# Two graph-attention layers on one core: new order lists, and a first round with block-diagonal folds

**Profiler page.** The page is one execution under the profiler, slowest core; times in us unless marked ns, Lnnn a source line. Parts: engine busy times, 40 slices in busy tenths (PEclk is TensorE's granted clock), DMA queues, the critical chain, the costliest instruction groups (busy, mean ns, idle before and its releaser), DMA issues. The chain is left out here.

```text
span 3881.3 us, 101996 instructions
## 1 busy us (share of the span) xinstructions
PE 3702.0 (95%) x31056; PEld 3210.7 (83%) x31056; DVE 2754.0 (71%) x9432; ACT 1708.1 (44%) x5075; POOL 1354.6 (35%) x2071
## 2 busy tenths in 40 slices
PE   7999999999999999999999999999999999999996
PEld 5888888888888888888888888888888888888885
DVE  3677777677777777777777777776777777777775
ACT  2444444444444444444444444444444444444442
POOL 2333333333334333333333333333333343343331
PEclk8999999999999999999999999999999999999998
DMA  3132232222322332332332322322323223323323
GB/s 91 67 109 99 93 106 96 99 98 96 106 98 90 108 103 86 106 107 84 109 104 88 109 102 90 105 97 99 102 95 103 99 89 108 103 88 104 109 83 104
DMA packets 250393, 381.35 MB, mean 98 GB/s; under 512 B 41376, under 2 KB 174016, under 8 KB 250368
## 3 DMA queue, kind: packets, MB, share of 16 engines
q1 hardware_dynamic: 249776, 379.68, 29.0%
q0 software_dynamic: 592, 1.35, 0.2%
HBM read 179.61 MB, written 167.77 MB: 90 GB/s over the span
## 5 line engine op out<-in xcount | busy, mean ns | idle before, releaser
L508 POOL TENSOR_SCALAR prob<-prob,rsum 128x256 f32<-128x256 f32 x512 | 240.2, 481 | 870.8 <-DVE rsum L806 870.8
L593 ACT ACTIVATE att<-att,nmax 128x256 f32<-128x256 f32 x1024 | 508.0, 501 | 10.0 <-DVE nmax L748 10.0
L748 DVE CUSTOM_DVE_ANT_0 att<-bank,mask 128x256 f32<-128x256 f32 x1024 | 385.7, 419 | 62.8 <-DMA scratch<-att 57.0
L941 PE MATMUL bank<-gT,w_k 128*128 128x256 f32 x3072 | 428.3, 289 | 0.5 <-DVE k L829 0.5
L759 DVE SCALAR_TENSOR_TENSOR att<-bank,att 128x256 f32<-128x256 f32 x1024 | 388.7, 416 | 55.2 <-ACT att L593 51.4
L941 PE MATMUL bank<-gT,w_q 128*128 128x256 f32 x3072 | 418.8, 286 | 0.0
L941 PEld LDWEIGHTS bank<-gT,w_q 128*128 128x128 f32 x3072 | 380.4, 189 | 33.7 <-issue 24.6
L941 PEld LDWEIGHTS bank<-gT,w_k 128*128 128x128 f32 x3072 | 380.2, 189 | 27.1 <-issue 25.0
L941 PEld LDWEIGHTS bank<-gT,w_map 128*128 128x128 f32 x3072 | 367.9, 188 | 33.9 <-DVE gT L789 31.4
L941 PE MATMUL bank<-hT,w_qkv 128*128 128x256 f32 x3072 | 387.1, 282 | 7.9 <-DVE hT L789 4.2
L949 PE MATMUL bank<-w_v,gT 128*128 128x512 f32 x1536 | 385.5, 399 | 1.2 <-DVE q L722 1.2
(11 more groups left out here) (134 smaller groups left out, 7175.3 us busy)
## 6 DMA issues: line engine op xcount, KB each, us to landing
scratch<-att SPq DMA_DIRECT2D x256, 512.0 KB, 2.7
uT<-scratch SPq DMA_DIRECT2D x1024, 128.0 KB, 2.9
x_in<-x SPq DMA_DIRECT2D x64, 512.0 KB, 3.9
x_res<-x_mid SPq DMA_DIRECT2D x64, 512.0 KB, 2.9
out<-x_res SPq DMA_DIRECT2D x64, 512.0 KB, 2.8
adj<-adj SPq DMA_DIRECT2D x64, 64.0 KB, 1.9
att<-gcn_map POOLq DMA_DIRECT2D x2, 512.0 KB, 8.9
att<-map_rows SPq DMA_DIRECT2D x1, 1024.0 KB, 5.4
```

What stands on the lines that cost most here:

```text
L508: last = g.tensor_scalar(prob0[:, hd, c, :], prob0[:, hd, c, :], rsum0[:, hd, c:c + 1], 0.0, ALU.mult, ALU.add)
L593: s_.activation(e_sl, e_sl, ACT.Exp, bias=nmax1[:, p, c, e:e + 1], scale=-1.0, accum_out=esum1[:, p, c, e:e + 1]).then_inc(exp1_done, 1)
L748: v_.tensor_tensor_reduce(out=att[:, p % 2, :, e, c, :, :].rearrange("p b j f -> p b (j f)"), in0=in_blocks(score_bank[e][:, c * N:c * N + ...
L941: last = t_.matmul(dst, w(ws, k)[:, t * 128:t * 128 + 128], rhs[:, rs, k, :], start=(k == 0 and i == 0), stop=(k == KT - 1 and i == 2))
```

**Starting point.**

- time, median of three runs: 3888.5 us (3888.38 to 3891.86)
- the profiled execution: 3883.13 us, span 3881.3 us
- mean granted TensorE clock: 0.992
- busy share of the span: PE, PEld, DVE, ACT, POOL: 95%, 83%, 71%, 44%, 35%
- first score of a round to the first score of the next, in the middle: 1000.60 to 1059.20 us
- first score step of all (end of the first round): 117.86 us
- PE busy in 20:40, 40:60, 80:100 us: 16.07, 16.36, 17.53 of 20 us
- granted clock in these three: 0.78, 0.80, 0.74

**Task.**

```python
h = maximum(layernorm(x), 0);  x = x + layer0(h, adj)
h = maximum(layernorm(x), 0);  x = x + layer1(h, adj)

# layer 0
q, k, v = split_heads(x @ Wq), split_heads(x @ Wk), split_heads(x @ Wv)
attn = softmax(where(adj, q k^T * scale, -max))
out = (attn @ v) @ Wo + bo

# layer 1  (sm = adj)
m = embs @ map_w.T + map_b
n = m / norm(m)                       # by head
cos_adj = (n n^T * ~sm > 0.1)
q, k = m @ q_w.T + q_b, m @ k_w.T + k_b
p = softmax(where(sm, -1e10, q k^T / 8)) * keep
adj = cos_adj * p
v = embs @ gcn_map_w.T + gcn_map_b
out = relu((adj @ v) @ gcn_W.T / (adj.sum(-1) + 1))
```

**Patch.** All five order lists are written anew; the steps in them stay the same. In the first round the value folds use a 128x128 block-diagonal gcn_w, with four products of 128 columns in place of eight of 64; gcn_map comes by the hardware queue in one load behind the fourth weight; the bias folds go through their four columns in turn for each piece of the weights, on a bank that a product with zeros has cleared; the second-stage weights are loaded at other points; and the folds stand before other steps.

```diff
     TENSOR = [
-        ("score", 0), "ht0a", "ht0b", ("k", 2), "qk0", "qk1", ("cos", 0), ("score", 1), "s0", "s1", ("q", 2), "qk2", "qk3",
-        ("vv", 0), "pt0", ("cos", 1), ("score", 2), "s2", "s3", ("vv", 1), "pt1", "v0", "pt2", "pt3", ("cos", 2), "av",
-        ("value", 0), ("k", 3), "wo0", ("back", 0), "wo1", ("value", 1), ("q", 3), ("back", 1), ("cos", 3), ("score", 3),
-        "ht1a", "ht1b", ("value", 2), "m0", "m1", "m2", "m3", "q0", ("back", 2), "ss", "k0", "q1", ("value", 3), "rt", "k1",
+        ("score", 0), "ht0a", "ht0b", ("k", 2), "qk0", "qk1", ("q", 2), ("cos", 0), "s0", "s1", ("score", 1), "qk2", "qk3",
+        ("vv", 0), "pt0", ("score", 2), ("cos", 1), "s2", "s3", "v0", "pt1", ("vv", 1), "pt2", "pt3", ("cos", 2), "av",
+        ("value", 0), ("cos", 3), "wo0", "wo1", ("k", 3), ("back", 0), ("q", 3), ("value", 1), "ht1a", "ht1b", ("back", 1),
+        ("score", 3), "m0", "m1", "m2", ("value", 2), "m3", "q0", ("back", 2), "ss", "q1", "k0", ("value", 3), "rt", "k1",
         "bc0", "bc1", ("back", 3)
     ]
     SCALAR = [
-        "ht0a", "ht0b", ("unit", 0), ("k", 2), ("unit", 1), "qk0", ("exp_a", 0), "qk1", ("q", 2), "exp0", ("exp_b", 0), "qk2",
-        "qk3", ("exp_a", 1), "pt0", "exp1", ("exp_b", 1), "exp2", "pt1", "exp3", ("exp_a", 2), "pt2", "pt3", ("exp_b", 2),
-        "av", ("value", 0), ("k", 3), ("value", 1), ("q", 3), "ht1a", "ht1b", ("exp_a", 3), "m0", ("exp_b", 3), "m1", "m2",
-        ("value", 2), "m3", "q0", "k0", "q1", ("value", 3), "k1"
+        "ht0a", "ht0b", ("unit", 0), ("k", 2), "qk0", "qk1", ("q", 2), "exp0", ("unit", 1), ("exp_a", 0), "qk2", ("exp_b", 0),
+        "exp1", "qk3", ("exp_a", 1), "pt0", ("exp_b", 1), "exp2", "exp3", "pt1", "pt2", "pt3", ("exp_a", 2), ("exp_b", 2),
+        "av", ("value", 0), ("q", 3), ("k", 3), ("value", 1), "ht1a", "ht1b", ("exp_a", 3), "m0", ("exp_b", 3), "m1",
+        ("value", 2), "m2", "m3", "q0", "q1", "k0", ("value", 3), "k1"
     ]
     VECTOR = [
-        "ht0a", "ht0b", ("score_a", 0), ("score_b", 0), "qk0", "qk1", ("k", 2), "s0", "s1", ("q", 2), ("cos_a", 0),
-        ("score_a", 1), ("cos_b", 0), ("flip_a", 0), "qk2", "sum0", ("score_b", 1), ("vv", 0), "qk3", ("factor", 0),
-        ("cos_a", 1), ("flip_b", 0), "s2", "sum1", "s3", ("cos_b", 1), "sum2", ("score_a", 2), "sum3", ("vv", 1),
-        ("score_b", 2), "v0", ("flip_a", 1), ("flip_b", 1), ("cos_a", 2), ("cos_b", 2), ("flip_a", 2), ("flip_b", 2), "av",
-        ("back", 0), "wo0", ("k", 3), "wo1", ("factor", 1), ("q", 3), "norm1", ("back", 1), ("factor", 2), ("score_a", 3),
-        "ht1a", "ht1b", ("cos_a", 3), ("score_b", 3), ("cos_b", 3), ("flip_a", 3), ("flip_b", 3), "stats0", ("back", 2), "q0",
-        "ss", "norm0", "k0", "q1", ("factor", 3), "rt", "bc0", "bc1", "k1", ("back", 3)
+        "ht0a", "ht0b", ("score_a", 0), ("score_b", 0), ("k", 2), "qk0", "qk1", ("q", 2), "s0", "sum0", "s1", ("score_a", 1),
+        ("cos_a", 0), ("cos_b", 0), "qk2", ("score_b", 1), ("vv", 0), "qk3", ("flip_a", 0), ("flip_b", 0), "s2", "sum1", "s3",
+        "sum2", ("cos_a", 1), ("factor", 0), "v0", "sum3", ("cos_b", 1), ("flip_a", 1), ("flip_b", 1), ("score_a", 2),
+        ("vv", 1), ("score_b", 2), ("cos_a", 2), ("cos_b", 2), "av", ("flip_a", 2), "wo0", "wo1", ("flip_b", 2), ("back", 0),
+        ("factor", 1), "norm1", ("k", 3), ("q", 3), ("factor", 2), "ht1a", "ht1b", ("score_a", 3), ("score_b", 3), ("back", 1),
+        ("cos_a", 3), ("cos_b", 3), ("flip_a", 3), ("flip_b", 3), "stats0", "q0", "ss", ("factor", 3), ("back", 2), "q1",
+        "norm0", "k0", "rt", "bc0", "bc1", "k1", ("back", 3)
     ]
     POOL = [
-        ("unit", 0), "mask0", "sum0", ("unit", 1), "mid", "sum1", "sum2", "sum3", "rstd1", ("back", 0), "m0", ("back", 1),
+        ("unit", 0), "mask0", ("unit", 1), "sum0", "mid", "sum1", "sum2", "sum3", "rstd1", ("back", 0), "m0", ("back", 1),
         "m1", "m2", "m3", "rstd0", "pow", ("back", 2), "mask1", ("back", 3)
     ]
     PBANKS = 3
-    SYNC = [("spill", 0), ("shift", 0), "x", ("spill", 1), ("shift", 1), ("spill", 2), ("shift", 2), ("spill", 3), ("shift", 3), "adj", ("out", 0), "move"]
+    SYNC = [
+        ("spill", 0), "x", ("shift", 0), ("spill", 1), ("shift", 1), ("spill", 2), ("shift", 2), ("spill", 3), ("shift", 3),
+        "adj", ("out", 0), "move"
+    ]
...
-        gcn_w = sb("gcn_w", [128, DH])
+        gcn_w = sb("gcn_w", [128, 128])
...
-        gcn_bb = v1[:, 0, :].rearrange("p (h m) -> p h m", m=128)
+        gcn_bb = mask1[:, :, :].rearrange("p c n -> p (c n)").rearrange("p (h m) -> p h m", m=128)
...
-        SPLIT_HIGH = at(SCALAR, ("qk0", "qk2"), 4)
-        SPLIT_LOW = at(VECTOR, ("qk1", "qk3"), 4)
+        SPLIT_HIGH = at(SCALAR, ("qk0", "qk1"), 4)
+        SPLIT_LOW = at(VECTOR, ("qk1", "qk2"), 4)
         BIAS_V, BIAS_Q, BIAS_K = 4, 5, 10
         VALUE_W, QUERY_W, KEY_W = range(0, 4), range(6, 10), range(11, 15)
         FOLDS = 15
-        def first(order, names):
-            return next(s for s in order if s in names)
+        def before(order, *places):
+            work = {}
+            for names, folds in places:
+                step = next((s for s in order if s in names), None)
+                work[step] = work.get(step, ()) + folds
+            return work
         TAIL = ("q0", "k0", "q1", "k1", "vv0", "vv1")
-        def in_order(order, names, work):
-            return dict(zip([s for s in order if s in names], work))
-        FOLD = {**in_order(TENSOR, ("s2", "pt0"), ((0, 1), (2, 3))), "av": (4,), "ht1a": (5, 6), "m0": (7,), "m1": (8,), "m2": (9,),
-                first(TENSOR, TAIL + ("m3",)): (10, 11, 12, 13, 14)}
-        FOLD_HIGH = {**in_order(SCALAR, ("exp2", "exp3", "pt1", "pt2"), ((0,), (1,), (2,), (3,))), "m0": (6, 7), "m1": (8,), "m2": (9,),
-                     first(SCALAR, TAIL + ("m3",)): (11, 12, 13, 14)}
-        FOLD_LOW = {"sum2": (0, 1), "av": (2, 3), "wo0": (4,), "ht1b": (5,), first(VECTOR, TAIL + ("ss",)): (6, 7, 8, 9, 10, 11, 12, 13, 14)}
+        FOLD = before(TENSOR, (("s0",), (0, 1, 2, 3)), (("s2",), (4,)), (("pt3", "av"), (5, 6)), (("wo0",), (7, 8, 9)), (("ht1a",), (10, 11)),
+                      (TAIL + ("ss", "rt"), (12,)), (TAIL + ("rt",), (13, 14)))
+        FOLD_HIGH = before(SCALAR, (("exp0",), (0, 1)), (("exp1",), (2, 3)), (("av",), (6,)), (("ht1a",), (7, 8, 9)), (("m0",), (11,)),
+                           (TAIL + ("m3",), (12,)), (TAIL, (13, 14)))
+        FOLD_LOW = before(VECTOR, (("sum0",), (0, 1)), (("sum1",), (2, 3)), (("sum2",), (4,)), (("av",), (5, 6)), (("ht1a",), (7, 8, 9)), (("ht1b",), (10,)),
+                          (TAIL + ("ss",), (11, 12)), (TAIL + ("rt",), (13, 14)))
...
+                    if k == 3:
+                        sp.dma_start(gcn_rows, by_rows(gcn_map)).then_inc(gcn_rows_in, 16)
+                sp.wait_ge(stage_lo, 4)
+                sp.sem_inc(passed_sync, 1)
+                sp.dma_start(q_raw[1], by_rows(q_t)[:, 2:4, :]).then_inc(q_raw_in, 16)
+                sp.dma_start(k_raw[0], by_rows(k_t)[:, 0:2, :]).then_inc(k_raw_in, 16)
+                sp.wait_ge(fold_full, VALUE_W[-1] + 1)
+                sp.sem_inc(passed_sync, 1)
+                sp.dma_start(map_raw, by_rows(map_rows)).then_inc(map_raw_in, 16)
+                sp.wait_ge(stage_lo, 6)
+                sp.sem_inc(passed_sync, 1)
+                sp.dma_start(q_raw[0], by_rows(q_t)[:, 0:2, :]).then_inc(q_raw_in, 16)
...
                         if a is None:
-                            sp.wait_ge(fold_full, VALUE_W[-1] + 1)
+                            sp.wait_ge(fold_full, QUERY_W[-1] + 1)
                             sp.sem_inc(passed_sync, 1)
-                            sp.dma_start(map_raw, by_rows(map_rows)).then_inc(map_raw_in, 16)
-                            for i, f in ((0, BIAS_V), (1, QUERY_W[-1])):
-                                sp.wait_ge(fold_full, f + 1)
-                                sp.sem_inc(passed_sync, 1)
-                                sp.dma_start(k_raw[i], by_rows(k_t)[:, 2 * i:2 * i + 2, :]).then_inc(k_raw_in, 16)
+                            sp.dma_start(k_raw[1], by_rows(k_t)[:, 2:4, :]).then_inc(k_raw_in, 16)
...
                 for half in range(2):
                     part = slice(64 * half, 64 * half + 64)
-                    heads = slice(4 * half, 4 * half + 4)
-                    g.dma_start(gcn_rows[part, :, :], gcn_map.rearrange("(h p) d -> p h d", p=DH)[:, heads, :]).then_inc(gcn_in, 16)
-                    g.dma_start(gcn_w[part, :], gcn_t).then_inc(gcn_in, 16)
-                    g.dma_start(gcn_b[part, :], gcn_map_b.rearrange("(h p) -> p h", p=DH)[:, heads]).then_inc(gcn_in, 16)
+                    g.dma_start(gcn_w[part, part], gcn_t).then_inc(gcn_in, 16)
+                g.dma_start(gcn_b[:, :], gcn_map_b.rearrange("(h p) -> p h", p=128)).then_inc(gcn_in, 16)
...
                 if f in VALUE_W or f == BIAS_V:
-                    if f == 0:
+                    pe.wait_ge(gcn_in, 48)
```

(38 more changed lines are left out.)

**Outcome.** Faster: a run takes 3.2% less time than it did.

The changed kernel takes 3766.73 us (median of 4 runs, 3764.33 to 3767.53), against 3890.18 us of the kernel before in runs beside it: a ratio of 0.968, with a 95% interval of 0.966 to 0.970. Its profiled execution took 3767.53 us, with a span of 3765.7 us.

A forecast was written before the change was run, and what follows sets the result against it. The prediction took TensorE to bound the middle rounds, at 58.6 us from one first score to the next. It summed 3888.5 - 118 + 25 - 6 to about 3790 us, with a range of 3755 to 3850.

The forecast's parts named there:

- two waits in each round go: Middle rounds: TensorE's waits for scaled probabilities (0.91 us late) and the scratch read (0.75 us late) should go.
- the read is hidden by more work between the value steps: Between layer 0's first two value steps TensorE gets about 2 us more work, so the scratch read should be hidden.
- the two waits are worth 118 us: Middle rounds: 61.6 us for the scratch read plus 56.7 us for scaled probabilities, about 1.9 us in each of 62.
- 0.4 us a round, 25 us, come back as new waits: Middle rounds: new, smaller waits at layer 1's transposes, cos of the last pair and the output product; 25 us given back.
- The step named: Layer 1's transposes follow the second output product about 1 us sooner, with statistics and normalisation between; a new wait likely.
- the first round is worth 6 us: First round: wider value folds save about 4 us of 9.8; the 2.5 us key-weight wait may go.
- VectorE's stop between the first two masked scores of layer 0, until the first exponential is done, is the danger: With the nearer normalisation it might cost TensorE 2.2 us each round, about 3900 us; chance of slower 0.09.

**Why the prediction was right, and where it missed.**

The main cause of the gain: in the 62 middle rounds, which TensorE bounds, the new lists took away two waits of TensorE, and a round fell from 58.81 to 57.17 us, 102 us in all. With the new lists alone on the old kernel the time was 3771.8 us, against 3891.0 us before and 3766.7 us with the whole change.

- **That two waits in each round go: right.** The second probability transpose waited 0.91 us for the scaled probabilities, and the second value step about 1 us for the scratch read; neither is left in the changed kernel, nor with the new lists alone. The first goes with the half of the lists ahead of layer 0's attention product (it stays, 55.4 us in 3500, when only the other half is new). Whether it was ScalarE's earlier softmax or VectorE's shorter work ahead of the reciprocal was not separated.
- **That the read is hidden by more work between the value steps: half of it.** The longer distance does it alone (no such wait with only the second half of the lists new), but the first half, with the old distance, cut it from 59.1 to 11.3 us. There the write to the scratch (the spill) that the read follows leaves sooner: its issue came 28.3 us after the round's first score before and 24.9 us after. The forecast looked at the reader's side and not at when the writer came.
- **That the two waits are worth 118 us: too small.** A round lost 1.64 us although a new wait of 0.84 us came, so what went was worth some 2.5 us a round, not 1.9. Of the 1.64 us, 1.16 were idle time and 0.48 busy time of TensorE for the same products. The reading that fits is that a part of a wait counts as busy: with the second transpose's wait gone, 1.06 us went between the start of the product ahead and its own start, for 0.91 us of idle time, and the weight loads waited longer than the products (102.4 us in 132 waits for the read, where the products had 59.1 us in 81). The loads' waits bound the price from above.
- **That 0.4 us a round, 25 us, come back as new waits: too small.** It was 0.84 us, 51 us. The step named is the right one, the normalisation ahead of the layer 1 transposes, but the cause given, that the transposes stand nearer, is not the whole. With only the first half of the lists new, where they stand as before, they waited 0.6 us too: the old waits had covered it. Nor is one instruction at fault. With the normalisation moved ahead of a small factor step the kernel took 3785.1 us, 18 us more: the normalisation took 1.41 us beside an add of GpSimd instead of 0.99 us, and the factor step then delayed an eviction that TensorE needed.
- **That the first round is worth 6 us: too small, 13.9 us.** The value folds fell from 9.8 to 3.7 us of TensorE's time, where the forecast had 4 us less, and their bias fold, which it left out, from 2.2 to 1.1 us; of the wait of 2.5 us for the key weights 0.7 us are left. The granted clock rose too, from 0.78 to 0.98 between 20 and 40 us and from 0.74 to 1.00 between 80 and 100 us; what that gave was not sized. The new folds alone brought the end of the first round 6.3 us forward (on another chip), the lists alone 3.9 us, both together 13.9; why both give more than the sum was not tried.
- **That VectorE's stop between the first two masked scores of layer 0, until the first exponential is done, is the danger: not borne out.** The stop is there, 1.16 us in the round that was read, but TensorE does not wait behind it.
- **Not foreseen: a slow round at the loop's end.** The new first round has less code for TensorE (36 products and 36 weight loads less by the profile), and the round behind the loop of the 62 middle rounds took 63.39 us where the others take 57.17. With the new first round and the old lists it was slow too, 64.72 us against 58.72, and with the new lists and the old first round it was not. With 30 empty instructions ahead of the changed kernel's loop it took 57.28 us, so the place of the code decides.

So the forecast of 3790 us was 23 us too high. Some 9 us of that are the middle rounds: the waits taken away were sized some 35 us too small and the new wait some 26 us, and that these errors hid each other is luck. Some 8 us are the first round. Most of the rest is that the trace shows 115.6 us of gain and the timed runs 123.5, as the profiled execution of the kernel before was one of 3883.1 us.

**What to carry to other kernels.**

Where one engine bounds a round, the idle rows of its waits need not be their whole price: here 1.9 us of such rows went, and they were worth some 2.5 us. Read the idle rows of its weight loads too, and the busy time of the same work before and after. When waits go, look at what they had covered: the next step to arrive late is the one whose slack those waits had been. And a change of the code ahead of a loop can cost time at the loop's end (6.2 us here); a round time for every round, not a mean, shows it.

**What the runs showed of the hardware that was not expected.**

TensorE stopped for 3.04 us three products behind the loop's end, with nothing to wait for in the profile, and the granted clock was 0.50, 1.2 of 2.4 GHz, in the 3.1 us after it; no instruction packets of the DMA queues fell between 150 and 3600 us, and one came at the stop, between 3648 and 3650 us. With 30 empty instructions ahead of the loop the first such packet behind the loop came after 3653 us, and TensorE did not stop. In the two other kernels with the new first round a packet came at the stop as well (a stop of 2.78 us with the old lists, of 2.91 us with the normalisation moved). The Trainium skill, "Runtime: NRT & Kernel Launch", section "Instruction fetch mechanics", says that code is fetched in blocks, the next one in order while the present one runs, and: "Branching breaks sequential prefetch." It means a branch that is taken; here the stop of 3.04 us came where the loop's branch is no longer taken, so the trace agrees only in that a packet of code came at the stop. That the block's border lies just behind the loop in the kernels that stop and elsewhere in the others fits the runs, but is inferred.

VectorE's normalisation of two tiles took 1.41 us while GpSimd added two SBUF tiles, and 0.99 us where only its first 0.07 us lay beside that add. A product of 128x4 values took 0.71 us beside the add; its median over the kernel is 0.16 us. In the changed kernel's timeline of VectorE, and of GpSimd:

```profile
1055.21 0.71 DVE L788 TENSOR_TENSOR fac<-rec,keep 128x4 f32<-128x4 f32 x1
1055.84 0.99 DVE L675 TENSOR_SCALAR h<-x_mid,mv,rstd 128x512 f32<-128x512 f32 x2
```

```profile
1055.17 0.74 POOL L510 TENSOR_TENSOR x_res<-x_res,rel 128x256 f32<-128x256 f32 x1
```

The small product ended within 0.01 us of the add (1055.92 and 1055.91). The Trainium skill, "SBUF — State Buffer", section "Who interferes with whom", says that the second pair of VectorE's ports is shared with GpSimd under an exclusive lock, and that an instruction of VectorE with two SBUF inputs contends with one of GpSimd that reads SBUF. The small product has two such inputs, started 0.04 us behind the add and ended with it, so the trace agrees there. What held the normalisation, which has one tile as input, no run here separates.
